# Host-made block layouts for the inputs, and three slots instead of two for the halves of the exponentials

**Profile.** The page is one execution under the profiler, slowest core; times in us unless marked ns, Lnnn a source line. Parts: engine busy times, 40 slices in busy tenths (PEclk is TensorE's granted clock), DMA queues, the critical chain, the costliest instruction groups (busy, mean ns, idle before and its releaser), DMA issues.

```text
span 454.8 us, 5608 instructions; the slowest of 8 cores (443.9 to 454.8 us)
## 1 busy us (share of the span) xinstructions
PE 416.3 (92%) x1968; PEld 193.0 (42%) x1968; DVE 223.1 (49%) x510; ACT 160.7 (35%) x308; POOL 112.6 (25%) x119
## 2 busy tenths in 40 slices
PE   4999975599999997999999999999999999998980
PEld 1544422144444443444444444444444444444440
DVE  4699966737576544532433242533433343454322
ACT  5554528444432150402412332643141213335110
POOL 0001526986341211221132131112201020120110
PEclk9999989699999998999999999999999999999996
DMA  8999994698476559834572554536254434434321
GB/s 218 285 316 314 258 252 152 144 320 229 108 180 129 135 180 159 161 74 122 131 155 53 116 138 79 137 87 138 46 147 109 94 90 95 94 69 95 71 48 50
DMA packets 92707, 65.72 MB, mean 145 GB/s; under 512 B 70400, under 2 KB 72448, under 8 KB 92544
## 3 DMA queue, kind: packets, MB, share of 16 engines
q1 hardware_dynamic: 89472, 54.81, 48.7%
q0 software_dynamic: 3200, 10.49, 9.6%
HBM read 45.36 MB, written 3.15 MB: 107 GB/s over the span
## 4 chain that ended last, share of the span: by engine, by line
PE 69%; DMA 15%; SPq 9%; DVE 3%; issue 1%; ACT 1%; POOL 0%; POOLq 0%; DVEq 0%; ACTq 0%
PE O L688 31%; PE T L665 14%; PE S L665 12%; DMA spare<-p_rows 11%; PE B L665 9%; SPq L406 5%; DMA wv<-x_t 4%; PE A L727 2%; SPq L422 2%; DVE p_rows L1099 1%; SPq L510 1%; SPq L400 1%; DVE stats L1112 0%; SPq L513 0%; ACT x_cols L851 0%
## 5 line engine op out<-in xcount | busy, mean ns | idle before, releaser
L688 PE MATMUL O<-x_rows,spare 128*128 128x512 f16 x768 | 181.5, 388 | 16.5 <-DMA spare<-p_rows 16.3
L688 PEld LDWEIGHTS O<-x_rows,spare 128*128 128x128 f16 x768 | 75.5, 100 | 108.7 <-DMA spare<-p_rows 21.0
L665 PE MATMUL S<-x_cols,y 128*128 128x512 f16 x384 | 89.3, 384 | 3.9 <-issue 3.3
L665 PE MATMUL T<-x_cols,y 128*128 128x512 f16 x384 | 87.4, 379 | 0.0
L1099 DVE TENSOR_TENSOR p_rows<-rows,p_rows 128x512 f16<-128x512 f32 x64 | 46.0, 721 | 28.5 <-ACT p_rows L851 28.1
L665 PEld LDWEIGHTS S<-x_cols,y 128*128 128x128 f16 x384 | 37.7, 99 | 51.0 <-issue 6.8
L595 POOL DMA_INDIRECT rows<-adj,pick x32 | 30.8, 961 | 110.7 <-DVE p_rows L1099 108.8
L851 ACT ACTIVATE p_rows<-rows 128x512 f16<-128x512 f32 x64 | 39.8, 623 | 48.8 <-DMA spare<-p_rows 48.7
L665 PEld LDWEIGHTS T<-x_cols,y 128*128 128x128 f16 x384 | 37.6, 98 | 45.3
L1085 DVE CUSTOM_DVE_ANT_0 rows<-T,rows 128x512 f32<-128x512 f32 x32 | 22.0, 688 | 64.5 <-issue 39.5
L1085 DVE CUSTOM_DVE_ANT_0 rows<-S,rows 128x512 f32<-128x512 f32 x32 | 22.0, 688 | 48.5 <-issue 28.1
(11 more groups left out here) (150 smaller groups left out, 308.0 us busy)
## 6 DMA issues: line engine op xcount, KB each, us to landing
rows<-adj_own SPq DMA_DIRECT2D x32, 256.0 KB, 8.5
x_rows<-x SPq DMA_DIRECT2D x7, 1024.0 KB, 17.9
x_rows<-x_t SPq DMA_DIRECT2D x4, 1024.0 KB, 17.1
spare<-x_t SPq DMA_DIRECT2D x2, 1024.0 KB, 11.8
wv<-x_t SPq DMA_DIRECT2D x2, 1024.0 KB, 14.6
spare<-adj_own SPq DMA_DIRECT2D x8, 256.0 KB, 4.3
x_rows<-wq SPq DMA_DIRECT2D x4, 256.0 KB, 5.2
x_rows<-wk SPq DMA_DIRECT2D x4, 256.0 KB, 5.7
```

The source lines that it names most:

```text
L665: mm = pe.matmul(psum, sta(a, k), mov(b, k), start=(k + a + b == 0), stop=(k == KC - 1 and a == 1))
L688: mm = pe.matmul(O[n % 2][:, :], pT[:, k % 2, a, j, :], xn[:, g * JB + j, b, :], start=(g + j + a + b == 0), stop=(g == G - 1 and j == JB ...
```

**Old kernel.**

| what | before |
|---|---|
| median of 3 runs | 457.18 us |
| the profiled execution's own time | 457.02 us |
| its span, slowest core (the cores: 443.9 to 454.8 us) | 454.8 us |
| TensorE busy | 416.3 us (92%) |
| VectorE / ScalarE / GpSimd busy | 223.1 / 160.7 / 112.6 us |
| chain that ended last: TensorE / DMA / sync queue | 69% / 15% / 9% |
| DMA packets | 92,707, of them 70,400 under 512 B and 20,096 from 2 KB to under 8 KB |

**Reference program.**

```python
def layer0(x, adj):                      # x 4096 x 512, adj 4096 x 4096
    q, k, v = x @ Wq.T + bq, x @ Wk.T + bk, x @ Wv.T + bv
    a = q @ k.T / sqrt(512) + adj + adj
    return softmax(a) @ v

def layer1(x, adj):                      # W 8 x 512 x 64
    feats = einsum('nf,hfd->hnd', x, W)
    dense = leaky(e_self[:, :, None] + e_neigh[:, None, :]) - 1e10 * (1 - adj)
    return relu(concat_heads(softmax(dense) @ feats + b))

x = layernorm(x + layer0(x, adj))
out = layernorm(x + layer1(x, adj))
```

**Change tried.** The host lays out x and its transpose in blocks, so that what one partition receives from one load of 1 MB lies in one run of 8 KB in memory (before: four runs of 2 KB); the own rows' transpose comes in runs of 2 KB (before: 512 B), and the bias `bq` in runs of 16 B (before: 4 B). The halves of the exponentials and their turned blocks get a third slot (`NP = 3`, a new tile `p_third`), and the sync engine, ScalarE and VectorE make each block one block further ahead of the value product. The order on TensorE is the same. In the general path one semaphore is merged into another.

```diff
+    NP = 3
-        pr = sb("p_rows", [P, 2, 2, KB], F16)
+        pr = sb("p_rows", [P, NP, 2, KB], F16)
+        third = sb("p_third", [P, 2, JB, P], F16)
-        pT = spare[:, 0:2, :].bitcast(F16).rearrange("p s (a j q) -> p s a j q", a=2, j=JB)
+        pT = [spare[:, s, :].bitcast(F16).rearrange("p (a j q) -> p a j q", a=2, j=JB) for s in range(2)] + [third]
...
             def turn_exp(k):
                 sp.wait_ge(p_lo, k + 1)
-                if k < 2:
+                if k == 0:
                     keys_split(sp, G)
-                else:
-                    sp.wait_ge(pv_done, k - 1)
+                elif k >= NP:
+                    sp.wait_ge(pv_done, k - NP + 1)
...
-                sp.dma_start(xt_stage[g % NXT], x_t[:, g * KB:(g + 1) * KB].rearrange("(c p) k -> p c k", p=P)
+                sp.dma_start(xt_stage[g % NXT], x_t_blocks[g].rearrange("p (c k) -> p c k", c=KC)
...
-                sp.dma_start(xn_stage[g], x[g * KB:(g + 1) * KB, :].rearrange("(j p) d -> p j d", p=P)
+                sp.dma_start(xn_stage[g], x_n_blocks[g].rearrange("p (j d) -> p j d", j=JB)
...
-                    src = x_own_t[:, t * P:(t + 1) * P].rearrange("(c p) q -> p c q", p=P)
+                    src = x_own_t_blocks[t]
...
-            sp.dma_start(bqc[:, :], bq.rearrange("(c p) -> p c", p=P), allow_slow_non_contiguous=True).then_inc(bq_in, 16)
+            sp.dma_start(bqc[:, :], bq).then_inc(bq_in, 16)
...
             def tiles(b, e):                       # sync engine
-                turn_exp(b * G)
+                for k in range(NP - 1):
+                    turn_exp(b * G + k)
                 if b == 0:
                     load_x(KC)
...
-                        if n * G + g + 1 < e * G:
-                            turn_exp(n * G + g + 1)
+                        if n * G + g + NP - 1 < e * G:
+                            turn_exp(n * G + g + NP - 1)
...
             def exp_hi(k):                         # ScalarE
-                if k >= 2:
-                    act.wait_ge(*turned(k - 2))
+                if k >= NP:
+                    act.wait_ge(*turned(k - NP))
...
             def tiles(b, e):                       # ScalarE
-                for k in range(LAG):
+                for k in range(NP):
                     exponent(b, k)
-                exp_hi(b * G)
+                    if k < NP - 1:
+                        exp_hi(b * G + k)
...
-                        if n * G + g + LAG < e * G:
-                            exponent(*divmod(n * G + g + LAG, G))
-                        if n * G + g + 1 < e * G:
-                            exp_hi(n * G + g + 1)
+                        if n * G + g + NP < e * G:
+                            exponent(*divmod(n * G + g + NP, G))
+                        if n * G + g + NP - 1 < e * G:
+                            exp_hi(n * G + g + NP - 1)
...
             def tiles(b, e):                       # VectorE
-                exp_lo(b * G)
+                for k in range(NP - 1):
+                    exp_lo(b * G + k)
```

More of the change, by code:

```diff
@@ L29, with adj_resnorm_kernel @@
 LN2 = 0.6931471805599453
-def adj_resnorm_kernel(nc, x, x_t, x_own, x_own_t, adj, adj_own, wq, bq, wk, wv_t, bv, w1, b1, a_self, a_neigh, out):
+def adj_resnorm_kernel(nc, x, x_n_blocks, x_t_blocks, x_own, x_own_t_blocks, adj, adj_own, wq, bq, wk, wv_t, bv, w1, b1, a_self, a_neigh, out):
     N, D = x.shape
@@ L191, in adj_resnorm_kernel @@
         p_hi, p_lo, pv_done = sems("p_hi p_lo pv_done")
-        p_turned = [sem("p_turned0"), sem("p_turned1")]
+        p_turned = [sem(f"p_turned{k}") for k in range(NP)]
         rs_set, rinv_set, z_set = sems("rs_set rinv_set z_set")
@@ L205, in adj_resnorm_kernel @@
         (g_m_in, g_w_in, g_x_in, g_turned, g_copied, g_feats_done, g_feats_set, g_en_done, g_en_set, g_en_out, g_en_in,
-         g_adj_in, g_chain, g_logits, g_shift, g_exp, g_tr, g_pc, g_mm, g_o, g_res_in, g_res, g_mv, g_rstd, g_norm,
+         g_adj_in, g_chain, g_logits, g_shift, g_exp, g_tr, g_pc, g_mm, g_o, g_res, g_mv, g_rstd, g_norm,
          g_stored) = [sem(f"general_{name}") for name in (
@@ L209, in adj_resnorm_kernel @@
              "e_out", "e_in", "adj_in", "chain", "logits", "shift", "exp", "turned", "copied", "multiplied", "heads_set",
-             "residual_in", "result", "moments", "rstd", "normed", "stored")]
+             "result", "moments", "rstd", "normed", "stored")]
         HEADS = H * OWN
@@ L318, in turned @@
         def turned(k):
-            return p_turned[k % 2], 16 * (k // 2 + 1)
+            return p_turned[k % NP], 16 * (k // NP + 1)
         def columns(v):
@@ L393, in load_rows @@
                 elif what == "head" and own(n):
-                    dst = columns(dst)
-                    src = x_own_t[:, t * P:(t + 1) * P].rearrange("(c p) q -> p c q", p=P)
+                    src = x_own_t_blocks[t]
                 elif own(n):
@@ L411, in turn_exp @@
                 sp.wait_ge(p_lo, k + 1)
-                if k < 2:
+                if k == 0:
                     keys_split(sp, G)
-                else:
-                    sp.wait_ge(pv_done, k - 1)
-                sp.dma_start_transpose(pT[:, k % 2].rearrange("p a j q -> p (a j) q"),
-                                       pr[:, k % 2].rearrange("p a m -> p (a m)")).then_inc(p_turned[k % 2], 16)
+                elif k >= NP:
+                    sp.wait_ge(pv_done, k - NP + 1)
+                dst = pT[k % NP][:, :, :, :].rearrange("p a j q -> p (a j) q")
+                sp.dma_start_transpose(dst, pr[:, k % NP].rearrange("p a m -> p (a m)")).then_inc(p_turned[k % NP], 16)
             def load_xt(g):
@@ L562, in general @@
                         sp.wait_ge(g_turned, NT + OWN)
-                    sp.dma_start(xr[:, 0, :], x1_d[t * P:(t + 1) * P, :]).then_inc(g_res_in, 16)
+                    sp.dma_start(xr[:, 0, :], x1_d[t * P:(t + 1) * P, :]).then_inc(g_x_in, 16)
                     sp.wait_ge(g_norm, t + 1)
@@ L687, in values @@
                     for a, b in ((0, 0), (0, 1), (1, 0)):
-                        mm = pe.matmul(O[n % 2][:, :], pT[:, k % 2, a, j, :], xn[:, g * JB + j, b, :],
+                        mm = pe.matmul(O[n % 2][:, :], pT[k % NP][:, a, j, :], xn[:, g * JB + j, b, :],
                                        start=(g + j + a + b == 0), stop=(g == G - 1 and j == JB - 1 and a == 1))
@@ L882, in exp_hi @@
                 act.wait_ge(exp_done, k + 1)
-                if k >= 2:
-                    act.wait_ge(*turned(k - 2))
-                scaled(pr[:, k % 2, 0], rows[:, n % 2, g * KB:(g + 1) * KB], 1.0).then_inc(p_hi, 1)
+                if k >= NP:
+                    act.wait_ge(*turned(k - NP))
+                scaled(pr[:, k % NP, 0], rows[:, n % 2, g * KB:(g + 1) * KB], 1.0).then_inc(p_hi, 1)
             def attended(n):
@@ L1098, in exp_lo @@
                 dve.wait_ge(p_hi, k + 1)
-                dve.tensor_tensor(pr[:, k % 2, 1], rows[:, n % 2, g * KB:(g + 1) * KB], pr[:, k % 2, 0], ALU.subtract
+                dve.tensor_tensor(pr[:, k % NP, 1], rows[:, n % 2, g * KB:(g + 1) * KB], pr[:, k % NP, 0], ALU.subtract
                                   ).then_inc(p_lo, 1)
@@ L1241, in tiles @@
             def tiles(b, e):
-                exp_lo(b * G)
+                for k in range(NP - 1):
+                    exp_lo(b * G + k)
                 for n in range(b, e + 1):
                     for g in range(G):
-                        if n * G + g + 1 < e * G:
-                            exp_lo(n * G + g + 1)
+                        if n * G + g + NP - 1 < e * G:
+                            exp_lo(n * G + g + NP - 1)
                         block_of = score_at(n, g, b, e)
@@ L1379, in general @@
                     then(dve.tensor_tensor(g_out[:, t, :], g_out[:, t, :], b1b[:, :], ALU.add))
-                    dve.wait_ge(g_res_in, 16 * (t + 1))
+                    dve.wait_ge(g_x_in, 16 * (NT + OWN + t + 1))
                     dve.scalar_tensor_tensor(out=xr[:, 0, :], in0=g_out[:, t, :], scalar=0.0, in1=xr[:, 0, :], op0=ALU.max,
@@ L1401, with blocks @@
     R = x.shape[0] // CORES
+    def blocks(a):
+        return np.ascontiguousarray(a.transpose(0, 2, 1, 3).reshape(a.shape[0], 128, -1))
     same = {
         "x": x,
-        "x_t": np.ascontiguousarray(x.T),
+        "x_n_blocks": blocks(x.reshape(-1, 4, 128, 512)),
+        "x_t_blocks": blocks(x.T.reshape(4, 128, -1, 512).transpose(2, 0, 1, 3)),
         "adj": adj,
         "wq": np.ascontiguousarray(inputs["L0_gnn_Wq"]),
-        "bq": np.ascontiguousarray(inputs["L0_gnn_bq"]),
+        "bq": np.ascontiguousarray(np.asarray(inputs["L0_gnn_bq"]).reshape(4, 128).T),
         "wk": np.ascontiguousarray(inputs["L0_gnn_Wk"]),
@@ L1416 @@
     per_core = [{**same, "x_own": np.ascontiguousarray(x[c * R:(c + 1) * R]),
-                 "x_own_t": np.ascontiguousarray(x[c * R:(c + 1) * R].T),
```

(3 more changed lines are left out.)

**Predicted.** TensorE was taken to set the end for most of the span, with gains only where it starves. First tile 6 to 7 us, middle 3, last tiles 8, layouts 3: together 20 of 457.2 us, so 437 us, range 427 to 448.

**Outcome.** Change in run time: -2.5%.

| | us, median | ratio to the kernel before, 95% interval |
|---|---|---|
| before / after, first comparison | 457.07 / 445.13 | 0.9751 (0.9703 to 0.9799) |
| before / after, again on another chip, beside the parts | 456.41 / 447.42 | 0.9801 (0.9763 to 0.9840) |

The change makes the kernel 2.0 to 2.5% faster, 9 to 12 us. A run on one die can be disturbed, which costs it some 22 to 34 us; the ratios leave such runs out, the plain medians do not.

A forecast was written before the change was run, and what follows sets the result against it.

The forecast's parts named there:

- The main cause: Ahead of value products: 16.5 us of TensorE idle time, 16.3 ended by a turned block; the third slot hides more latency.
- The terms for the slots: Gains from turning blocks one block earlier: 6 to 7 us first tile, about 3 us middle, some 8 us last tiles.
- 2.8 us lost to the clock: First tile: about 2.8 us lost to TensorE's clock, beside 9.2 us idle; 6 to 7 us of both would go.
- The lead of one block: Turning a block one block earlier hides about one value product and its score more latency, some 5 to 6 us.
- The last tiles: No scores lie between value products there; some 8 of 14.6 idle us go, the closing chain stays.
- The stall in the middle: The one stall in the middle, a turn of 9.21 us, gives about 3 us.
- The first tile: In 75 to 95 us, of 9.2 us idle and about 2.8 us lost to the clock, 6 to 7 us go.
- GpSimd's low halves of x: First tile: GpSimd, busy all 20 us with them, keeps the rest of the loss after 6 to 7 us go.
- The layouts: Longer runs for x and its transpose land the last keys sooner in 55 to 75 us; taken as 3 us.
- The way to the other side: Longer packets of x delay eight first-tile turns 2 us each, VectorE waits eat the end's gain: about 463 us; slower 0.04.

**Why the prediction was right in its direction and its bounds, and about 1.7 to 2.2 times too large.**

The forecast was 437 us, 20 us less, in a range of 427 to 448. Measured were 445.1 us, 11.9 us less, and on another chip 447.4 us, 9.0 us less.

- **The main cause: TensorE starved for turned exponentials, and a third slot, filled one block further ahead, takes most of that.** This was forecast, and shown: with the slots alone, all loads as before, TensorE's idle time ahead of the value products fell from 16.1 to 6.1 us (medians of the cores), and the kernel took 450.5 us beside 456.4 us (0.9871, 0.9820 to 0.9922). With the layouts alone it stayed at 16.7 us. The slots make two thirds of the gain; on the same chip the new layouts brought the other 3.1 us.
- **The terms for the slots were too large together.** 6 to 7 us in the first tile, 3 us in the middle and 8 us in the last tiles make 17 to 18 us. TensorE waited for turned blocks for 16.3 us in all, and the forecast added 2.8 us lost to the clock, so little of either was left to stay. But 7.1 us of idle time ahead of the value products stayed, all of it in the first tile. The lead of one block was put at 5 to 6 us, but the product written for it, 2 x 12 x 0.388 us, is 9.3 us; 12 products in a stream take 2.59 us, so a value product and a score take 5.2 us. With the slots alone the sixth turn (the DMA transpose of the sixth block) was issued 6.5 us sooner, so the lead itself was about right.
- **The last tiles were mis-sized: 8 us forecast, 3.9 us measured.** The term was taken from the 14.6 us in which TensorE is idle after 400 us. Most of these belong to the closing chain behind the last value product, 18.2 us long before and after, which the forecast itself had said would stay. What the slots could reach was the idle time between the value products, 0.49 + 1.84 + 0.35 + 0.24 = 2.9 us, and 0.9 us of products' ends that no next product overlaps: a product takes 2.76 us, but in a stream the next one starts after 2.59 us. All of that went, on every core.
- **The stall in the middle was mis-sized: 3 us forecast, 0.6 us measured.** The 0.6 us are of the median core. The 9.21 us turn stands on the chain of the slowest core, and this core did lose 4.2 us there: 2.4 us idle, and a value product of 4.35 instead of 2.59 us. After the change the middle of the slowest core takes 247.2 instead of 251.3 us. But four of the eight cores lost nothing, and the next slowest, at 453.9 us, lost 1.0 us. What one core loses counts only until another is the slowest: without the losses of the middle on any core the slowest core of that trace would take 452.9 instead of 454.8 us, 1.9 us less (an estimate from the spans of its cores).
- **The first tile was mis-sized: 6 to 7 us forecast, 2.7 us measured**, and 1.8 us in a second trace of the change. The forecast let a turn take as long as before and start earlier. But a block turned earlier is issued while the loads of x and the adjacency are still in the same queue. The sixth turn was issued at 106.0 us before and 94.8 us after, 11.2 us sooner; it took 3.4 us before and 9.8 us after, and landed at 110.2 and 104.9 us, only 5.3 us sooner (medians of the cores). With the slots alone it took 9.6 us. In the Trainium skill, "DMA: Bandwidth & Descriptors", section "Queues, rings and completion order", each DMA engine consumes the descriptors of one queue in ring order; the trace agrees, with 3.0 to 3.1 us for a turn in a quiet queue and 6 to 10 us behind the loads.
- **What then held the first tile** was in part what the forecast had: GpSimd's low halves of x. After the change the chain of the slowest core runs through 19.5 us of them, then through a gather that GpSimd issues between them (8.61 us). With that gather of the first picked rows issued earlier, TensorE's transposes of these rows started 2.9 us earlier and the sixth value product no earlier: an adjacency load of 10.86 us and VectorE's fixed order came next, and that load too had stood behind a load of x that waited for a low half. At least two paths lie close together there, and no run made the low halves faster.
- **The layouts were about right: 3 us forecast, 3.1 us measured**, 2.5 us when put in alone. The reason held too: the last keys landed sooner, at 54.4 instead of 58.6 us. The longer runs raised the rate: in 7 to 55 us, with the DMA engines busy for a share of 0.96 or more on every core, a core drew 298 GB/s before and 315 GB/s after, and 294 GB/s with the large loads put back to runs of 2 KB and the rest of the change kept (medians of the cores). "DMA: Bandwidth & Descriptors" in the Trainium skill, section "Specifications", puts the smallest transfer that runs at line rate at 512 B; here 2 KB runs, four times that, were still 5 to 7% slower than 8 KB runs, and the measurement decides. At 315 instead of 298 GB/s the bytes of these 48 us come some 2.6 us sooner (an estimate), so the rate is most of the 4.2 us; where the rest comes from is not shown. The sync engine gets ahead as well: it issued the last key load at 32.3 instead of 43.4 us, and at 43.9 us with the large loads back in 2 KB runs.
- **The way to the other side**, turned blocks held back by the longer packets of x, has its price in the traces only in part. It asked for 2 us more on each of the eight turns of the first tile, 16 us; they took 42.7 us before and 49.9 us after, and 47.6 us in a second trace of the change. With the slots alone, without long packets, they took 47.5 us, so most of it comes with the earlier issue, and the waits of the first tile still fell from 11.1 to 7.1 us.

**What to carry to other kernels.**

Price a deeper buffer by the idle time of the engine that it feeds, wait by wait, and not by the length of the transfer on the chain or by the idle share of a window that also holds the end of the kernel; hold the sum of the terms against all of that engine's waits. A transfer moved earlier may move into a busier queue: ask what else the queue holds at the new time, for an issue 11.2 us sooner landed 5.3 us sooner here. An edit that starts a kernel earlier can be given back at the next tight buffer, as when the layouts alone, with two slots, had won 4.2 us by tile 1 and 1.3 us at the end of the same trace.

**What the runs showed of the hardware that was not expected.**

- Laying out one load of 1 MB as 128 runs of 8 KB instead of 512 of 2 KB raised the rate of DMA engines that were busy for a share of 0.96 or more either way: in 7 to 55 us, as medians of the cores, the kernels with 2 KB runs drew 292 to 298 GB/s and those with 8 KB runs 306 to 315 GB/s. It also let the sync engine issue the eighth such load 11 us sooner.
- A DMA transpose of 256 KB lands in 3.0 to 3.1 us in a quiet queue, and in 6 to 10 us when it is issued behind loads of 1 MB (medians of the cores for each turn of the first tile).
- TensorE's granted clock was low where TensorE had waited: in the first tile it was 0.74 in 75 to 95 us before, where TensorE worked 10.78 of 20 us, and 0.87 after, where it worked 17.63 us. The share of work alone does not give it: in 55 to 75 us after, with 15.63 us of work, it was 0.96. The value product at 102.72 us, behind a wait for the gather, took 5.12 us, the next ones 2.59 us.
